# Four graph layers on 32 batches: own buffers for each batch's stages, and one recurrent chain per batch

## The chip, the cores and the metric

The kernel runs on one core of a Trainium2 chip. The core has a matrix engine (TensorE, PE in the profile, with its weight loads listed as PEld), three engines for elementwise work (VectorE = DVE, ScalarE = ACT, GpSimd = POOL) and a queue for transfers (SyncE = SP). Each engine works through its own list of instructions in order and waits at semaphores for the others. The metric is the device time of one execution in microseconds.

## The reference

The input `x` has 32 batches of 256 nodes with 256 features; `adj` is one 256 x 256 matrix of zeros and ones for all of them. Four layers follow each other, each with a residual and a normalisation of the rows:

```
x = norm(x + L0(x))      # graph attention: s1_i + s2_j, leaky relu, * adj, softmax, att @ (x W0), elu
x = norm(x + L1(x))      # q k^T * adj, rows divided by their norm, times v
x = norm(x + L2(x))      # normalised adj @ x @ W2 + bias
x = norm(x + L3(x))      # three recurrent steps with shared weights (a gated unit, GRU below):
    a  = adj @ h
    r  = sigmoid(W4 a + U3 h + b);  z = sigmoid(W3 a + U3 h + b)
    hv = tanh(W5 a + U5 (r * h) + b);  h = (1 - z) * h + z * hv
```

All is float32 to a small error: the kernel splits each operand into a high part (`_hi`) and a rest (`_lo`), and makes each product of three matmuls, hi*hi, lo*hi and hi*lo (two where `adj`, which has no rest, is one side).

## The kernel before

Batches go through in 16 groups of two (`g`, and `b` = 0, 1). Every engine's list is written out by hand: `first_turns`, then a loop whose body is `merged(turn)`, then `last_turns`. A turn works on several groups at once: in the loop layer 0 of group `turn`, layers 1 and 2 of group `turn - 1`, and the recurrent steps of groups `turn - 2` and `turn - 3`. `at(2, gate_z, 0, 1)` puts that step of group `turn - 2` at this place of the engine's list. No planner runs when the kernel is built; the order is the text.

Layers 0 to 2 of batch `b` ("the front") share one set of buffers: `hs`, `pt`, `yv`, `E`, `HB`, `Y` and the two PSUM banks of `pF[b]` ("front", lines 74 to 77) hold first what layer 0 needs, then what layers 1 and 2 need. So layer 0 of batch `(g + 1, b)` can only begin when layer 2 of `(g, b)` is nearly through: line 730 lets `x0_hi` write `hs` only after the product `u2` of the group before, and `l0_s2_rows` (405 to 412) waits until layer 2's result has left the bank (`y_ready`).

The recurrent layer takes both batches of a group as one: its state `hT` is 128 x (2 halves of the features) x 512 columns, 256 per batch. Each gate product is a matmul with a 128 x 128 piece of a weight as the standing operand and 512 columns of state streamed past it (`weighted`, 345 to 348; `gate_u3_hi`, `gate_r`, `gate_z`, `candidate_a`, `candidate_rh`). The semaphores and banks go by the half `i` of the features, not by batch: `pA[i]` ("aggregate") holds aggregation, candidate and transposed state of half `i`, `pR[i]` ("gates") the gates. Step `t + 1` needs both halves of step `t` in full, since every output half takes both input halves, so each group has one chain of dependent work: aggregate, `a_hi` / `a_lo` (ScalarE's copy and VectorE's rest), gate r, tanh (`tr`, 874), `reset` (1291), `rh_hi` / `rh_lo`, candidate, tanh (`hv`, 888), `h_gain` (1308), `h_new` (1314), `h_to_N` (559), and again.

The loads at the start are four groups on one queue (233 to 262): `load_first` (W0, the two attention vectors, `adj`, `beta`), the first two batches, `load_third` (13 transfers), `load_second` (Wq, Wk, Wv). TensorE's list begins with the transposition of `adj`, then the attention vectors (395), then a test whether `adj` has any rest (402), whose answer picks one of two copies of the whole list (703 to 709): the first product on a batch, `l0_s2_rows` (411), stands behind that test.

Of the kernel before, what the change touches and what calls it, by code (L numbers as in the profile page):

```python
# [5 lines left out]
P = 128  # L6
ALU = mybir.AluOpType
# [5 lines left out]
BG = 2  # L13
# [12 lines left out]
def four_layer_gnn_kernel(  # L26
# [24 lines left out]
    with ctx:  # L51
# [22 lines left out]
        def banks(name, columns=512):  # L74
            return [ctx.enter_context(nc.psum_tensor(f"{name}{b}", [P, columns], F32)) for b in range(BG)]

        pF, pA, pR = banks("front", 1024), banks("aggregate"), banks("gates")
# [3 lines left out]
        minus_half = sb("minus_half", [P, BG * NT])  # L81
        eps = sb("eps", [P, NT])
        eps4 = sb("eps4", [P, BG * NT])
# [11 lines left out]
        gqk = split("gqk", [P, DT, D])  # L95
        w2 = split("w2", [P, DT, D])
# [15 lines left out]
        X0 = both("X0", [P, NT, D])  # L112
        X1 = both("X1", [P, NT, D])
        X2 = both("X2", [P, NT, D])
        xT = both_split("xT", [P, DT, N])
        E = both("E", [P, NT, N])
        E2 = both("E2", [P, NT, N])
        s12 = both("s12", [P, NT, 2])
        s1x = both("s1x", [P, NT])
        products = both("products", [P, NT, 2, D])  # L120
        nmx = both("nmx", [P, 2 * NT])
        rs = both("rs", [P, 2 * NT])
        hs = both_split("hs", [P, NT, D])
# [11 lines left out]
        st3 = sb("st3", [P, BG * NT, 6])  # L135
        mv3 = sb("mv3", [P, BG * NT, 2])
        ln3 = sb("ln3", [P, 4, BG * NT])
        R, SQ = E, E2
        XB = HB


        XH = sb("XH", [P, BG * NT, D])
        XR = sb("XR", [P, BG * NT, D])
        YO = sb("YO", [P, BG * NT, D])
        hN = split("hN", [P, DT, BG * NT, P])
        hT = sb("hT", [P, DT, BG * N])
        hTs = split("hTs", [P, DT, BG * N])
        aT = split("aT", [P, DT, BG * N])
        tr = sb("tr", [P, DT, BG * N])
        tz = sb("tz", [P, DT, BG * N])  # L150
        rh = sb("rh", [P, DT, BG * N])
        rhs = split("rhs", [P, DT, BG * N])
        keep = sb("keep", [P, DT, BG * N])
        hv = sb("hv", [P, DT, BG * N])


        w3_s, w4_s, w5_s = [t[:, :, :].rearrange("p a b -> p (a b)").rearrange("p (k c) -> p k c", k=DT)
# [1509 lines left out]
```

## Time and profile before

| what | us |
|---|---|
| median of 3 runs (lowest, highest) | 1320.99 (1319.74, 1321.94) |
| the profiled execution's own time | 1319.56 |
| its span, first to last instruction | 1317.8 |
| PE busy (95% of the span), 7209 matmuls | 1250.9 |
| DVE busy (78%) | 1026.9 |
| ACT busy (64%) | 848.5 |
| POOL busy (30%) | 389.7 |

The span is what the profiler saw between the first and the last instruction; the execution's own time is 1.8 us longer. A matmul's listed duration overlaps its neighbours', since the engine is pipelined: the distance between the starts of two matmuls is what one costs. The page's 40 slices show PE at nine tenths or more from the sixth slice to the thirty-seventh, and less at both ends; PEclk, the granted share of full speed, is below full in the first four slices and in the last.

### The profile page before, as it was taken

To read this page: it belongs to the slowest core of one execution; us is meant where nothing else is said; L and a number is where in the kernel's file an instruction comes from. 1 tells how busy PE (TensorE), PEld (TensorE's weight loads), DVE (VectorE), ACT (ScalarE), POOL (GpSimd) and SP (SyncE) were. 2 spreads that over 40 slices of the span, in tenths; PEclk is the share of its full clock that TensorE was granted. 3 is DMA by queue.
4 is the path that set the end of the run, shared out by engine and by line. 5 is a ranking of instruction groups with operands and counts; after the bars stand their busy time and mean duration, and the time that the engine had idled before them with its cause. 6 is when DMAs were issued, how large, how long until landed. Compare 5 with 4: busy or idle time off the path is not lost.

```text
span 1317.8 us, 22298 instructions
## 1 busy us (share of the span) xinstructions
PE 1250.9 (95%) x7209; PEld 1079.7 (82%) x7209; DVE 1026.9 (78%) x2406; ACT 848.5 (64%) x1692; POOL 389.7 (30%) x683
## 2 busy tenths in 40 slices
PE   4578999999999999999999999999999999999895
PEld 3467888888888888888888888888888888888674
DVE  5667877888887888878788787878887787866654
ACT  3465757667575766767676676767667676765543
POOL 1333232242324223232422323242232423222200
PEclk9879999999999999999999999999999999999998
DMA  4000000000010000001000000100000010000000
GB/s 144 17 6 27 9 9 33 17 33 16 0 40 8 32 16 32 16 0 40 8 32 16 32 16 0 45 3 32 16 32 16 0 48 0 32 16 1 33 16 17
DMA packets 27120, 29.77 MB, mean 23 GB/s; under 512 B 3281, under 2 KB 22225, under 8 KB 27089
## 3 DMA queue, kind: packets, MB, share of 16 engines
q1 hardware_dynamic: 27088, 29.37, 6.8%
q8 instruction: 17, 0.28, 0.1%
q14 instruction: 15, 0.11, 0.0%
HBM read 12.59 MB, written 8.39 MB: 16 GB/s over the span
## 4 chain that ended last, share of the span: by engine, by line
PE 91%; DVE 4%; ACT 2%; issue 1%; POOL 0%; DMA 0%; SPq 0%; DVEq 0%; ACTq 0%; POOLq 0%
PE aggregate L330 27%; PE front L330 26%; PE gates L330 20%; PE gates L513 7%; PE gates L520 3%; PE front L354 3%; PE aggregate L559 3%; PE aggregate L493 1%; DVE hT L1314 1%; DVE hv L1308 1%; PE front L411 1%; DMA beta_c<-in_L_gnn_beta_dram 0%; DVE keep L1301 0%; ACT hv L888 0%; DVE products L1173 0%
## 5 line engine op out<-in xcount | busy, mean ns | idle before, releaser
L330 PE MATMUL gates<-aT_hi,w_hi 128*128 128x512 f32 x384 | 153.3, 399 | 0.0
L330 PE MATMUL gates<-aT_lo,w_hi 128*128 128x512 f32 x384 | 151.7, 395 | 0.0
L330 PE MATMUL gates<-aT_hi,w_lo 128*128 128x512 f32 x384 | 151.7, 395 | 0.0
L1535 POOL TENSOR_TENSOR ln<-mv,eps 128x2 f32<-128x2 f32 x96 | 32.3, 336 | 370.0 <-DVE mv L1157 369.8
L1291 DVE SCALAR_TENSOR_TENSOR rh<-tr,hT 128x512 f32<-128x512 f32 x96 | 76.0, 816 | 51.4 <-ACT tr L874 50.1
L874 ACT ACTIVATE tr<-gates,br 128x512 f32<-128x512 f32 x96 | 65.2, 687 | 74.9 <-PE gates L330 74.6
L794 ACT ACTIVATE X<-Y,ln 128x256 f32<-128x256 f32 x128 | 69.7, 593 | 53.2 <-POOL ln L1546 53.1
L330 PE MATMUL aggregate<-adjT_hi,hN_hi 128*128 128x256 f32 x384 | 97.2, 290 | 1.0 <-issue 0.9
L1522 POOL TENSOR_TENSOR hs_lo<-X,hs_hi 128x512 fp32r<-128x512 f32 x32 | 45.7, 1428 | 167.9 <-ACT hs_hi L717 167.9
L717 ACT ACTIVATE yv_hi<-front 128x512 fp32r<-128x512 f32 x96 | 57.4, 597 | 57.5 <-PE front L330 57.0
L330 PE MATMUL aggregate<-adjT_hi,hN_lo 128*128 128x256 f32 x384 | 94.2, 282 | 0.0
L888 ACT ACTIVATE hv<-aggregate,bh 128x512 f32<-128x512 f32 x96 | 65.9, 687 | 37.3 <-PE aggregate L330 34.5
L1148 DVE TENSOR_TENSOR rhs_lo<-rh,rhs_hi 128x512 fp32r<-128x512 f32 x96 | 65.2, 703 | 30.3 <-ACT rhs_hi L717 30.0
L330 PEld LDWEIGHTS gates<-aT_hi,w_lo 128*128 128x128 f32 x384 | 72.1, 188 | 17.4
L330 PEld LDWEIGHTS gates<-aT_hi,w_hi 128*128 128x128 f32 x384 | 72.2, 188 | 16.8
L330 PEld LDWEIGHTS gates<-aT_lo,w_hi 128*128 128x128 f32 x384 | 72.2, 188 | 16.1
L1308 DVE SCALAR_TENSOR_TENSOR hv<-tz,hv 128x512 f32<-128x512 f32 x96 | 66.1, 688 | 24.2 <-ACT hv L888 24.1
L883 ACT ACTIVATE tz<-gates,bz 128x512 f32<-128x512 f32 x96 | 63.8, 681 | 30.6 <-PE gates L330 30.6
L330 PE MATMUL aggregate<-rhs_hi,u_hi 128*128 128x512 f32 x192 | 79.4, 414 | 0.0
L1148 DVE TENSOR_TENSOR yv_lo<-front,yv_hi 128x512 fp32r<-128x512 f32 x96 | 65.9, 687 | 16.5 <-ACT yv_hi L717 14.8
L513 PE MATMUL gates<-hTs_hi,u_hi 128*128 128x512 f32 x192 | 77.8, 405 | 0.5 <-ACT hTs_hi L717 0.4
L1301 DVE SCALAR_TENSOR_TENSOR keep<-tz,hT 128x512 f32<-128x512 f32 x96 | 65.8, 698 | 15.4 <-ACT tz L883 15.4
(193 smaller groups left out, 4232.7 us busy)
## 6 DMA issues: line engine op xcount, KB each, us to landing
X<-in_x_dram SPq DMA_DIRECT2D x32, 256.0 KB, 2.7
XR<-XH SPq DMA_DIRECT2D x32, 256.0 KB, 2.4
out_dram<-YO SPq DMA_DIRECT2D x32, 256.0 KB, 2.2
tz<-in_L_gnn_w_w_dram SPq DMA_DIRECT2D x1, 512.0 KB, 6.8
tr<-in_L_gnn_w_w_dram SPq DMA_DIRECT2D x1, 512.0 KB, 7.6
rh<-in_L_gnn_w_w_dram SPq DMA_DIRECT2D x1, 512.0 KB, 8.3
hv<-in_L_gnn_W_dram SPq DMA_DIRECT2D x1, 256.0 KB, 2.8
arow<-in_L_gnn_a_dram SPq DMA_DIRECT2D x2, 128.0 KB, 3.7
```

What stands on the lines that cost most here:

```text
L330: mm = pe.matmul(o, l, r, start=start and j == 0, stop=stop and j == len(terms) - 1, skip_group_check=True)
L513: pe.matmul(pR[i][:, :], u3[w][:, k, i * P:i * P + P], hTs[0][:, k, :], start=k == 0 and w == 0, stop=False, skip_group_check=True)
L717: return act.activation(o, i, ACT.Copy)
L794: act.activation(o[k], Y[b][:, k, :], ACT.Identity, bias=ln[b][:, 3, k:k + 1], scale=ln[b][:, 1, k:k + 1]).then_inc(ready, 1)
L874: act.activation(tr[:, i, :], pR[i][:, :], ACT.Tanh, bias=br[:, i:i + 1], scale=0.5).then_inc(h[i]["r_ready"], 1)
L883: act.activation(tz[:, i, :], pR[i][:, :], ACT.Tanh, bias=bz[:, i:i + 1], scale=0.5).then_inc(h[i]["z_ready"], 1)
L888: act.activation(hv[:, i, :], pA[i][:, :], ACT.Tanh, bias=bh[:, i:i + 1]).then_inc(h[i]["hv_ready"], 1)
L1148: return dve.tensor_tensor(o, full, f32(hi), ALU.subtract)
L1291: dve.scalar_tensor_tensor(rh[:, i, :], tr[:, i, :], 1.0, hT[:, i, :], ALU.add, ALU.mult).then_inc(h[i]["rh_ready"], 1)
L1301: dve.scalar_tensor_tensor(keep[:, i, :], tz[:, i, :], -1.0, hT[:, i, :], ALU.add, ALU.mult).then_inc(h[i]["keep_ready"], 1)
L1308: dve.scalar_tensor_tensor(hv[:, i, :], tz[:, i, :], 1.0, hv[:, i, :], ALU.add, ALU.mult).then_inc(h[i]["gain_ready"], 1)
L1522: return pool.tensor_tensor(o, full, f32(hi), ALU.subtract)
```

## The change

What changes in the data:

- Layer 0 has its own buffers (`xs`, `pt`, `E`, `E2`, `Y0`, `st0`, `mv0`, `ln0`), semaphores and PSUM bank `pG[b]` ("attention"); layers 1 and 2 have theirs (`hs`, `yT`, `rel`, `SQ`, `XB`, `Y`) and bank `pF[b]` ("relation", now one bank instead of two). Layer 1's product of 512 columns (relation and values side by side) becomes two products of 256, `l1_v` and `l1_relation`.
- The recurrent layer has one chain per batch: all its buffers, semaphores and the banks `pA[b]`, `pR[b]` go by `b`. A gate matmul streams 256 columns instead of 512, so there are two where there was one. The candidate's part from `r * h` is cut into `candidate_rh_hi` and `candidate_rh_lo`, as `rh_hi` and `rh_lo` become ready. The three tanh work on 256 columns each (two instructions per batch, four per group instead of two).
- `adj` and `beta` get a load group and a semaphore of their own (`loaded_adj`), after the first two batches; `load_second` comes before `load_third`. The test of `adj` comes after the first products on two batches.
- POOL's scale and shift are one helper for all four layers; the loop begins at turn 5 for all engines (before: 3 on PE, 4 on the others), and all orders are new.

```diff
-        pF, pA, pR = banks("front", 1024), banks("aggregate"), banks("gates")
+        pG, pF, pA, pR = banks("attention"), banks("relation"), banks("aggregate"), banks("gates")
...
-        hT = sb("hT", [P, DT, BG * N])
+        hT = both("hT", [P, DT, N])
...
-                load_first(); load_x(0, 0); load_x(0, 1); load_third(); load_second(); load_x(1, 1); load_x(1, 0)
+                load_first(); load_x(0, 0); load_x(0, 1); load_adj(); load_second(); load_third(); load_x(1, 0)
...
-            def l1_rel_and_v(g, b):
-                    mm = passes(pF[b][:, i * 512:i * 512 + 512], [cut(xT[b], k, i * P, i * P + P) for k in range(DT)],
-                                [cut(yv[b], k, 0, N + D) for k in range(DT)], True, True)
+            def l1_v(g, b):
+                product(pF[b], xT[b], wv, D).then_inc(s["front_psum"], 1)
+            def l1_relation(g, b):
+                product(pF[b], xT[b], yT[b], N).then_inc(s["front_psum"], 1)
...
-            def gate_z(g, t, i):
-                pe.wait_ge(h[i]["r_ready"], 3 * g + t + 1)
-                weighted(pR[i][:, :], w34, i, (0, 1), aT, False, True).then_inc(h[i]["z_psum"], 1)
+            def gate_z(g, b, t):
+                pe.wait_ge(h[b]["r_ready"], 2 * (3 * g + t + 1))
+                product(pR[b], w34, aT[b], N, False, True).then_inc(h[b]["gate_psum"], 1)
...
-            turn_matrix("adjT"); turn_wa(); turn_flags()
+            turn_wa(); l0_s2_rows(0, 0); turn_matrix("adjT"); turn_matrix("gqk"); turn_matrix("wv")
+            l0_s2_rows(0, 1); l0_turn(0, 0); turn_matrix("u3"); l0_attend(0, 0); l0_turn(0, 1); l0_project(0, 0)
+            l0_attend(0, 1); turn_flags(); turn_matrix("w4"); l0_project(0, 1); x1_to_T(0, 0); turn_matrix("w34")
+            l0_s2_rows(1, 0); l1_y(0, 0); l1_v(0, 0); l0_s2_rows(1, 1)
...
             def x0_hi(g, b):
                 act.wait_ge(s["x_loaded"], 16 * g + 16)
-                once(act, s["front_psum"], in_bank(g - 1, "u2"))
-                copy(flat(hs[b][0]), flat(X0[b])).then_inc(s["x0_hi"], 1)
+                copy(flat(xs[b][0]), flat(X0[b])).then_inc(s["x0_hi"], 1)
...
-                act.activation(tz[:, i, :], pR[i][:, :], ACT.Tanh, bias=bz[:, i:i + 1],
-                               scale=0.5).then_inc(h[i]["z_ready"], 1)
+                for i in range(DT):
+                    act.activation(tz[b][:, i, :], pR[b][:, i * N:i * N + N], ACT.Tanh, bias=bz[:, i:i + 1],
+                                   scale=0.5).then_inc(h[b]["z_ready"], 1)
```

TensorE's list at the program's start. Before (`ident,adjN` transposes `adj`, `ident,wsum` the attention vectors, `ident,flags` is the test, `ident,s` is `l0_s2_rows`, `ident,E` is `l0_turn`, `gates<-YO,hv` and `gates<-ident,YO` are layer 1's matrices):

```order
L354 MATMUL aggregate<-ident,adjN 128x128 x4
L395 MATMUL aggregate<-ident,wsum 128x128 x4
L402 MATMUL front<-ident,flags 1x128
L705 TENSOR_LOAD flag
L706 COMPARE_AND_BRANCH
L411 MATMUL front<-ident,s 128x128 x4
L385 MATMUL gates<-YO,hv 128x256 x4
L354 MATMUL front<-ident,E 128x128 x4
L354 MATMUL gates<-ident,YO 128x128 x4
L354 MATMUL front<-ident,E 128x128 x4
```

The same place after the change (`attention` is layer 0's new bank, `relation<-ident,XR` transposes U3):

```order
L406 MATMUL aggregate<-ident,wsum 128x128 x4
L423 MATMUL attention<-ident,s 128x128 x2
L364 MATMUL aggregate<-ident,adjN 128x128 x4
L395 MATMUL gates<-YO,hv 128x256 x4
L364 MATMUL gates<-ident,YO 128x128 x4
L423 MATMUL attention<-ident,s 128x128 x2
L364 MATMUL attention<-ident,E 128x128 x4
L364 MATMUL relation<-ident,XR 128x128 x4
L345 MATMUL attention<-pt_hi,xs_hi 128x256
```

The attention vectors and the first batch's scores now come ahead of `adj`, and the test and its branch have left this place: they stand 45 and 88 rows into the list. U3 has moved ahead of the first attention product.

ScalarE's list around the end of layer 2 of the first group. Before (`yv_hi<-front` is `u2` of batch (0, 0), `hs_hi<-X` to `E<-E,rs` and `pt_hi` are layer 0 of group 1, `XH<-Y,ln` is layer 2's normalisation, `hN_hi<-XH` the recurrent layer's first copy):

```order
L717 ACTIVATE yv_hi<-front 128x2x256
L717 ACTIVATE hs_hi<-X 128x512
L749 ACTIVATE E<-front,s1x 128x256 x4
L756 ACTIVATE E,rs<-E,nmx 128x256 x2
L726 ACTIVATE w_hi<-aggregate 128x512
L756 ACTIVATE E,rs<-E,nmx 128x256 x2
L764 ACTIVATE E<-E,rs 128x256 x4
L794 ACTIVATE XH<-Y,ln 128x256 x2
L717 ACTIVATE pt_hi<-front 128x512 x2
L794 ACTIVATE XH<-Y,ln 128x256 x2
L717 ACTIVATE hN_hi<-XH 128x512
```

After (from `x1T_hi` of batch (1, 0); the first `X<-Y,ln` and `hs_hi` are layer 1's normalisation and layer 2's input of batch (0, 1); `E<-attention`, `E<-E` the elu of batch (1, 1); the second `xT_hi<-relation` is `u2` of batch (0, 1)):

```order
L779 ACTIVATE xT_hi<-relation 128x512
L850 ACTIVATE X<-Y,ln 128x256 x2
L899 ACTIVATE hs_hi<-X,dinv 128x256 x2
L836 ACTIVATE E<-attention 128x512
L850 ACTIVATE XH<-Y,ln 128x256 x2
L779 ACTIVATE yT_hi<-relation 128x512
L841 ACTIVATE E<-E 128x512
L779 ACTIVATE xT_hi<-relation 128x512
L779 ACTIVATE hN_hi<-XH 128x512
L779 ACTIVATE hs_hi<-relation 128x512
L779 ACTIVATE hT<-aggregate 128x512
L779 ACTIVATE hTs_hi<-hT 128x512
```

Before, scores, exponentials and scaling of group 1 stood between layer 2 and the recurrent layer. Now they stand earlier, the recurrent layer of batch (0, 0) begins on its own, and what stands before it is layer 1's end of the other batch and the end of layer 0 of batch (1, 1).

VectorE's list in the last group's recurrent steps, with the buffers' numbers. Before (from `hN_lo` of step 0 to `h_new` of step 1's first half):

```order
L1148 TENSOR_TENSOR hN_lo<-aggregate0,hN_hi 128x512
L1148 TENSOR_TENSOR hN_lo<-aggregate1,hN_hi 128x512
L1148 TENSOR_TENSOR hTs_lo<-hT,hTs_hi 128x1024
L1148 TENSOR_TENSOR aT_lo<-aggregate0,aT_hi 128x512
L1148 TENSOR_TENSOR aT_lo<-aggregate1,aT_hi 128x512
L1291 SCALAR_TENSOR_TENSOR rh<-tr,hT 128x512 x2
L1148 TENSOR_TENSOR rhs_lo<-rh,rhs_hi 128x512 x2
L1301 SCALAR_TENSOR_TENSOR keep<-tz,hT 128x512
L1308 SCALAR_TENSOR_TENSOR hv<-tz,hv 128x512
L1314 SCALAR_TENSOR_TENSOR hT<-keep,hv 128x512
```

After (0 and 1 are the two batches; from `hN_lo` of batch 1's step 0):

```order
L1222 TENSOR_TENSOR hN1_lo<-aggregate1,hN1_hi 128x512
L1222 TENSOR_TENSOR hTs1_lo<-hT1,hTs1_hi 128x512
L1371 SCALAR_TENSOR_TENSOR rh<-tr,hT0 128x512
L1222 TENSOR_TENSOR aT1_lo<-aggregate1,aT1_hi 128x512
L1371 SCALAR_TENSOR_TENSOR rh<-tr,hT1 128x512
L1222 TENSOR_TENSOR rhs1_lo<-rh,rhs1_hi 128x512
L1381 SCALAR_TENSOR_TENSOR keep1<-tz,hT1 128x512
L1222 TENSOR_TENSOR rhs0_lo<-rh,rhs0_hi 128x512
L1388 SCALAR_TENSOR_TENSOR hv1<-tz,hv1 128x512
L1394 SCALAR_TENSOR_TENSOR hT1<-keep1,hv1 128x512
L1381 SCALAR_TENSOR_TENSOR keep0<-tz,hT0 128x512
```

Before, all rows belong to the one chain of the group; after, the rows of two chains alternate, batch 0 one step ahead of batch 1.

## Rows read from the trace of the kernel before

**Rows 1.** Windows: length, busy us (instructions) by engine; PEclk, granted clock

```profile
0.00:94.00 94.00, 54.79 (x297) 47.24 (x298) 58.34 (x167) 45.71 (x101) 25.13 (x53) 0.87 0.18 56
...
200.00:1200.00 1000.00, 999.10 (x5851) 868.40 (x5850) 817.14 (x1906) 682.47 (x1372) 314.73 (x541) 1.00 0.06 21
1200.00:1308.00 108.00, 96.28 (x479) 77.78 (x477) 65.12 (x116) 53.50 (x87) 12.71 (x21) 0.98 0.04 15
```

**Rows 2.** Timeline of PE (start us, duration), a stretch of 512-column matmuls

```profile
659.79 0.40 PE L330 MATMUL gates<-aT_hi,w_hi 128*128 128x512 f32 x1
...
664.46 0.40 PE L330 MATMUL aggregate<-rhs_hi,u_lo 128*128 128x512 f32 x1
```

**Rows 3.** The same view, two stretches of 256-column matmuls

```profile
688.59 0.28 PE L330 MATMUL front<-pt_hi,hs_hi 128*128 128x256 f32 x1
...
691.33 0.28 PE L330 MATMUL front<-pt_hi,hs_lo 128*128 128x256 f32 x1
...
692.01 0.28 PE L330 MATMUL front<-w_lo,yv_hi 128*128 128x256 f32 x1
...
693.17 0.28 PE L330 MATMUL front<-w_hi,yv_lo 128*128 128x256 f32 x1
```

**Rows 4.** Timeline of PE from the start to the first recurrent step

```profile
15.31 1.38 PE L411 MATMUL front<-ident,s 128*128 128x128 f32 x4 [1.05 <-DVE flag L1137]
...
39.19 1.12 PE L354 MATMUL front<-ident,X 128*128 128x128 f32 x4 [4.70 <-ACT X L794]
...
72.39 0.36 PE L330 MATMUL front<-w_hi,yv_hi 128*128 128x256 f32 x1
...
94.00 0.36 PE L330 MATMUL aggregate<-adjT_hi,hN_hi 128*128 128x256 f32 x1
```

**Rows 5.** Timelines of DVE and of POOL between 74 and 94 us

```profile
78.98 0.74 DVE L1153 BATCH_NORM_STATS2 st<-Y 128x6 f32<-128x256 f32 x2
...
86.25 1.28 POOL L1522 TENSOR_TENSOR hN_lo<-XH,hN_hi 128x512 fp32r<-128x512 f32 x1 [2.54 <-ACT hN_hi L717]
```

**Rows 6.** What the first work waits for, and the loads' landing times

```profile
7.73 0.43 DVE L1077 CUSTOM_DVE_ANT_0 products<-hv,arow 128x256 f32<-128x256 f32 x1 [7.73 <-DMA beta_c<-in_L_gnn_beta_dram]
...
arow<-in_L_gnn_a_dram SPq DMA_DIRECT2D x2, 128.0 KB, 3.7
...
beta_c<-in_L_gnn_beta_dram SPq DMA_DIRECT2D x1, 0.5 KB, 5.0
```

**Rows 7.** What PE waited for from 1200 us, and the end of the run

```profile
PE aggregate L559 <- DVE hT L1314: 10.7, 10, 2.2
...
1307.48 0.66 PE L559 MATMUL aggregate<-ident,hT 128*128 128x128 f32 x4 [1.44 <-DVE hT L1314]
...
1307.34 1.52 DVE L1331 TENSOR_TENSOR YO<-aggregate,XR 128x512 f32<-128x512 f32 x2
...
1312.69 2.07 ACT L815 ACTIVATE YO<-YO,ln 128x256 f32<-128x256 f32 x4 [6.86 <-POOL ln L1556]
```

**Rows 8.** Branches of TensorE's program; DMA queues in use from 320 to 1180 us

```profile
L698 PEldq COMPARE_BRANCH  x13: 83/215/236, 261.6 to 1178.7; - x13
...
L706 PEldq COMPARE_BRANCH  x2: 93/1844/3594, 15.2 to 1307.5; - x2
...
q1 hardware_dynamic: 14864, 17.04, 6.1%
```

**Rows 9.** Groups by line: copies, low parts, tanh, and 256-column activations

```profile
L1148 DVE TENSOR_TENSOR yv_lo<-front,yv_hi 128x512 fp32r<-128x512 f32 x78 | 53.5, 686 | 3.2 <-ACT yv_hi L717 1.5
...
L883 ACT ACTIVATE tz<-gates,bz 128x512 f32<-128x512 f32 x80 | 53.1, 680 | 23.0 <-PE gates L330 23.0
...
L717 ACT ACTIVATE yv_hi<-front 128x512 fp32r<-128x512 f32 x78 | 46.6, 597 | 38.1 <-PE front L330 37.6
...
L749 ACT ACTIVATE E<-front,s1x 128x256 f32<-128x256 f32 x52 | 21.9, 476 | 31.3 <-PE front L411 31.2
...
L831 ACT ACTIVATE E<-front 128x256 f32<-128x256 f32 x52 | 19.4, 381 | 9.7 <-PE front L354 9.7
```

More of the change, by code:

```diff
@@ new lines, in first_turns @@
+                    candidate_rh_hi(1, 0, 0); gate_u3_hi(1, 1, 0); x1_to_T(2, 1); l0_attend(3, 0)
+                    candidate_rh_lo(1, 0, 0); l0_s2_rows(3, 1); candidate_a(1, 1, 0); gate_u3_lo(1, 1, 0)
+                    gate_r(1, 1, 0); l1_y(2, 1); h_to_N(1, 0, 0); l0_project(3, 0); candidate_rh_hi(1, 1, 0)
+                    gate_z(1, 1, 0); candidate_rh_lo(1, 1, 0); gate_u3_hi(1, 0, 1); aggregate(1, 0, 1, adj)
+                    l1_v(2, 1); gate_u3_lo(1, 0, 1); l2_aggregate(2, 0, adj); h_to_N(1, 1, 0); gate_r(1, 0, 1)
@@ new lines, in first_turns @@
+                    l1_relation(2, 1); l2_out(2, 0); aggregate(1, 1, 1, adj); candidate_a(1, 0, 1)
+                    l1_turn_rel(2, 1); gate_u3_hi(1, 1, 1); gate_u3_lo(1, 1, 1); candidate_rh_hi(1, 0, 1)
+                    candidate_rh_lo(1, 0, 1); gate_z(1, 0, 1); candidate_a(1, 1, 1); gate_r(1, 1, 1)
+                    l0_s2_rows(4, 0); x1_to_T(3, 0); l1_out(2, 1); h_to_N(1, 0, 1); gate_z(1, 1, 1)
+                    candidate_rh_hi(1, 1, 1); aggregate(1, 0, 2, adj); l1_y(3, 0); candidate_rh_lo(1, 1, 1)
@@ L590, in merged @@
+                    gate_u3_lo(3, 0, 0); gate_r(3, 0, 0); h_to_N(2, 1, 1); candidate_a(3, 0, 0); gate_u3_hi(2, 1, 2)
+                    aggregate(2, 1, 2, adj); gate_z(3, 0, 0)
                 def merged(turn):
@@ new lines, in merged @@
+                    at(2, h_to_N, 0, 1)
+                    at(2, candidate_a, 1, 0)
+                    at(2, gate_z, 1, 0)
+                    at(1, l0_attend, 1)
+                    at(2, aggregate, 0, 2, adj)
+                    at(2, candidate_rh_hi, 1, 0)
+                    at(2, candidate_rh_lo, 1, 0)
+                    at(0, l0_s2_rows, 0)
+                    at(2, gate_u3_hi, 0, 2)
+                    at(1, l0_project, 1)
+                    at(2, gate_u3_lo, 0, 2)
+                    at(1, l2_aggregate, 0, adj)
@@ new lines, in merged @@
+                    at(2, gate_r, 0, 2)
+                    at(2, h_to_N, 1, 0)
+                    at(2, gate_u3_hi, 1, 1)
+                    at(2, candidate_a, 0, 2)
+                    at(2, gate_z, 0, 2)
+                    at(2, candidate_rh_hi, 0, 2)
+                    at(2, aggregate, 1, 1, adj)
+                    at(1, l2_out, 0)
+                    at(1, x1_to_T, 1)
+                    at(2, candidate_rh_lo, 0, 2)
+                    at(2, gate_u3_lo, 1, 1)
+                    at(2, candidate_a, 1, 1)
@@ new lines, in merged @@
+                    at(2, gate_r, 1, 1)
+                    at(1, l1_y, 1)
+                    at(2, gate_z, 1, 1)
+                    at(0, l0_turn, 0)
+                    at(2, h_to_N, 0, 2)
+                    at(1, l1_v, 1)
+                    at(2, candidate_rh_hi, 1, 1)
+                    at(1, x3_to_T, 0)
+                    at(2, candidate_rh_lo, 1, 1)
+                    at(1, l1_relation, 1)
+                    at(1, aggregate, 0, 0, adj)
+                    at(1, gate_u3_hi, 0, 0)
@@ L1048, in _ @@
             first_turns()
[L1049 removed]
+            with act.Fori(5, G) as i:
                 merged(i)
```

1532 lines of the change are left out of this document (784 added, 748 removed).

## The prediction

> **What bounds the kernel now.** I first cut the span into windows by stage [rows 1]. From 200 to 1200 us TensorE is busy for 999 of 1000 us at the full granted clock, VectorE for 817, ScalarE for 682, POOL for 315. So in the long middle only TensorE's own work counts, and a shorter wait on another engine is worth nothing there. The first 94 us are different: 54.8 us busy at a granted clock of 0.87, so part of it ran at the lower level, 1.2 GHz, and 39.2 us were idle. From 1200 to 1308 us 11.7 us are idle. These two stretches and the last 10 us are what a new order can win.
>
> Next, TensorE's price list, by start-to-start distance, since listed durations overlap. In a stretch of 512-column matmuls [rows 2], 20 distances take 4.67 us: 0.2335 us each. For 256 columns [rows 3], 23 distances take 2.74 us (0.1191 each) and ten take 1.16 us (0.1160 each); I use 0.118.
>
> Then TensorE's timeline over the start [rows 4]. The first scores begin at 15.31, after a 1.05 us wait for the flags. Layer 0's result reaches the transposes at 39.19, after 4.70 us of idling. The last product of layer 2 has its last 12 matmuls from 72.39, so it ends near 73.8 (72.39 + 12 x 0.118). The first recurrent matmul starts at 94.00, 20.2 us later. What lies in between is seen on the other engines [rows 5]: VectorE's statistics of layer 2 begin only at 78.98, POOL's first `hN_lo` at 86.25, ending at 87.53. The order rows of ScalarE in the section on the change say why: the scores, exponentials and scaling of group 1 stand between layer 2's copy and its normalisation.
>
> The end [rows 7]: from 1200 us on TensorE waits 10.7 us, ten times, at `h_to_N` for `h_new`, at most 2.2 us each: the one chain of the last group with little beside it. After the last transposes (1307.48) residual (two times 0.76 us), statistics and normalisation of two batches end with four activations from 1312.69 to 1314.76, and the output after that; the span is 1317.8.
>
> **The change part by part.** All terms are against the profiled execution, 1319.56 us, which is 1.4 us under the median 1320.99.
>
> *Narrower matmuls.* Per group the recurrent layer issues 60 x 3 matmuls of 512 columns and layer 1 has 24, 204 in all, 3264 in 16 groups. Each becomes two of 256: 2 x 0.118 - 0.2335 = +0.0025 us, times 3264 = +8 us. With 0.1160 it is -5, with 0.1191 it is +15 [rows 2, 3]. I take +8, the mean of the stretches. Nothing hides this: TensorE is the bound where it falls.
>
> *The start.* `adj` and `beta` leave the first load group. The first work waits until 7.73 for `beta`, which takes 5.0 us to land where the attention vectors take 3.7 [rows 6]; both are issued from one queue, and I expect 2 us. `l0_s2_rows(0, 0)` no longer stands behind `adj`'s transposes, the flags and the branch; it can start near 10.6 instead of 15.31. Against this, U3's transposition and the layer 1 matrices now stand ahead of `l0_project(0, 0)`, so of these 4.7 us about 3.7 arrive at the first `x1_to_T`: 39.2 becomes about 35.5. From there to the end of layer 2 both batches took 34.6 us (39.19 to 73.8). The chain of one batch alone is, at row prices, about 9 us of its matmuls, five pairs of a copy and a low part at 0.60 + 0.69 [rows 9], 1.28 for a low part on POOL [rows 5], and statistics and normalisation, near 23 us bare; with the other batch's steps between I take 27, so layer 2 ends near 62.5. From there to the first aggregation 20.2 us become about 9, since scores and softmax of group 1 no longer stand in between, though ScalarE still does two products' copies and an elu first. Sum: 35.5 + 27 + 9, near 72 against 94.0: -22 us. The work in front is not less: counting both lists at the prices above, 36.6 us of matmuls stand before the first recurrent one before, and 39.5 after. So the gain is real TensorE time; I leave those 3 us out, since batch 1's chain starts later than batch 0's. Bounds: -10, if only the loads' and flags' part (some 4) and half of the second part hold; -32, if batch 0 meets no wait beyond its bare chain (23 for 34.6, then about 6 for 20.2, with 3.7 at the front: some 30, and 2 for the loads).
>
> *The end.* With two chains, one batch's gates stand beside the other's elementwise steps; the order rows of VectorE show them alternating. Of the 11.7 us I take back 8. Bounds -2 (the second chain ends alone) and -14 (all of it, and the lower clock of 0.98 on 108 us, some 2).
>
> *The tail.* Only one batch's residual, statistics and two of the four activations follow the last matmul: 0.76 + 1.0 + about 1 for statistics, -3. Bounds 0 and -4.
>
> *New waits in the middle.* ScalarE's tanh are cut: the six of a step on 512 columns, 680 ns each [rows 9], become twelve on 256. A 256-column activation takes 381 to 476 ns [rows 9], so a cut costs 2 x 381 - 680 = +0.08 to 2 x 476 - 680 = +0.27, and 18 cuts per turn 1.5 to 4.9 us. A turn is 917.1 us / 12 = 76.4 us long [rows 8], of which ScalarE works 0.682 x 76.4 = 52 and VectorE 62: there is room on average. But each step of a batch must now be ready within the other batch's shorter products, and `gate_z`, `candidate_rh_lo` and `l1_relation` queue everything of TensorE behind them when their copy is late. No row shows such a wait in the new order; before it is 0.9 us in 1000 [rows 1]. From below it is 0, from above two waits per turn like the shorter ones at the end (10.7 / 10 = 1.07 us [rows 7]) would be 2.1 x 11 turns = +24. I take +4, nearer to the row of the middle. POOL's common helper and the keep and scale steps lie beside this work (315 of 1000 us busy); they cost nothing unless a turn's order puts POOL last, which the same bound covers.
>
> Sum: 1319.56 + 8 - 22 - 8 - 3 + 4 = 1298.6; plus 1.4 to the median, 1300 us.
>
> **The rivals.** *Code loading.* The loop body grows: 448 matmuls per turn become 652 (448 + 204). Of TensorE's branches the back branch takes 0.215 us, 13 times, and the queues used from 320 to 1180 us show no instruction load; so the body of before is held. A jump to code that is not held takes 3.6 us, as the one at 1307.5 over the unused copy [rows 8]. If the larger body is no longer held, each of the ten jumps back (the loop now runs turns 5 to 15) costs up to 3.6 us more: +36, 1336 us, slower. It decides where the body no longer fits; nothing in the rows says where that is. That 45% more code does not fit gets a chance of 0.12.
> The Trainium skill (Runtime: NRT & Kernel Launch, section Instruction fetch mechanics) states that a taken branch whose target is outside a window of two pages of 256 instructions forces a fetch, and gives TensorE's store as 128 KiB, 2048 instructions. By the first the old body, two instructions to a matmul, would already miss each turn; the trace disagrees (0.215 us, no load). By the second the new body, an estimated 1380 instructions, would still fit. No run here shows the larger body yet.
>
> *Waits replace the idling.* The finer chains leave TensorE 1 to 1.5 us per turn behind, in 11 loop turns and four of filling some 15 to 20 us: 1300 + 11 to 16, about 1311 to 1316. For: VectorE at 82% with more, shorter steps in a fixed order. Against: 0.9 us of idling in 1000 now. Chance 0.2.
>
> *The recurrent layer does not start earlier.* If the first aggregation is held near 90 by the other batch's steps in the lists of ScalarE and VectorE, the change doesn't do what it says: -4 at the start, +8 columns, -11 at the end and tail, +4: about 1317 to 1318 with the 1.4, near no change. For: `take_x3_N` stands behind a copy for batch 1. Against: 15 fewer score and softmax rows in front. Chance 0.12.
>
> **How the numbers follow.** The forecast has 0.56, with a range of its own from 1288 to 1312. The range for 8 in 10 is 1284 to 1325: it starts with start, end and columns all near their good bounds (1300 - 16), and reaches over waits and the late start; above it lie the loading rival and an upper tail. What a measurement of this kernel can tell from no change is about 0.2%, 2.6 us. Faster by more (below 1318.3): forecast 0.54, waits 0.18, half of the late start 0.06, together 0.78. Same: 0.08, from the late start and the edges. Slower: 0.14, the loading and the waits at twice their bound.
>
> **What would show it.** Right: the first scores near 10.6, the first `x1_to_T` near 35.5, the first aggregation near 72; 256-column gate matmuls 0.118 apart; a turn of about 77 us; TensorE busy over 99% from 200 to 1200; under 4 us of waiting at `h_to_N` after 1200; some 7 us from the last transposes to the end. Wrong: an aggregation after 85; gate matmuls over 0.120 apart; instruction loads within the loop or back branches of microseconds; waits of a microsecond on a low part or a tanh that recur every turn.

## The result, and the profile after

The changed kernel takes 1283.79 us (median of 4 runs, 1282.20 to 1284.23) against 1320.37 in the same set of runs: a ratio of 0.9724, 95% interval 0.9711 to 0.9737, faster by 36.6 us. The forecast was 1300 us with a range from 1284 to 1325; the measured time lies 0.2 us below its lower end and 16 us below the forecast. The direction was right, the size was not.

Windows of the kernel after (length, busy us and instructions of PE, PEld, DVE, ACT and POOL, granted clock, DMA share, GB/s):

```profile
0.00:94.00 94.00, 66.61 (x466) 61.16 (x467) 71.91 (x217) 56.04 (x125) 28.80 (x61) 0.93 0.22 65
94.00:200.00 106.00, 106.00 (x908) 105.82 (x907) 85.80 (x212) 76.19 (x181) 34.39 (x60) 1.00 0.05 16
200.00:1200.00 1000.00, 998.34 (x8517) 996.25 (x8516) 824.01 (x1948) 716.68 (x1630) 336.68 (x570) 1.00 0.06 21
```

And of the kernel before, the one window that [rows 1] lack:

```profile
94.00:200.00 106.00, 100.63 (x586) 86.33 (x587) 83.79 (x208) 64.77 (x131) 35.55 (x65) 1.00 0.05 16
```

Against [rows 1] TensorE works 12 us more in the first 94 us, and idles no more from 94 to 200 us. In the long middle its busy share is the same, even a little lower (998.34 against 999.10). That row alone would say that the middle won nothing.

TensorE's timeline of the kernel after, at the places of [rows 4] and at the end (start, duration):

```profile
12.09 0.69 PE L423 MATMUL attention<-ident,s 128*128 128x128 f32 x2 [2.29 <-DVE s L1250]
...
37.71 0.63 PE L364 MATMUL relation<-ident,X 128*128 128x128 f32 x4 [2.42 <-ACT X L850]
...
79.97 0.29 PE L345 MATMUL aggregate<-adjT_hi,hN_hi 128*128 128x256 f32 x1
...
1273.99 0.66 PE L364 MATMUL aggregate<-ident,hT 128*128 128x128 f32 x4 [2.52 <-DVE hT L1394]
```

The first scores start at 12.09 instead of 15.31, layer 0's result arrives at 37.71 instead of 39.19, the first aggregation starts at 79.97 instead of 94.00, and the last transposes at 1273.99 instead of 1307.48; the span ends 7.7 us behind them (1281.7), before 10.3.

What TensorE waited for from 1200 us on (total, times, longest), the answer to [rows 7]:

```profile
PE aggregate L364 <- DVE hT L1394: 3.4, 5, 2.5
```

The length of a turn is the best measure of the middle, since every turn does the same work. The branch that closes TensorE's loop gives it (times, min/median/max ns, first and last start). After, then the kernels e1, e3 and e2 that are told below:

```profile
L757 PEldq COMPARE_BRANCH  x11: 76/208/233, 376.1 to 1139.5; - x11
```

```profile
L704 PEldq COMPARE_BRANCH  x13: 83/215/244, 261.4 to 1188.1; - x13
```

```profile
L698 PEldq COMPARE_BRANCH  x13: 83/215/237, 259.3 to 1171.2; - x13
```

```profile
L757 PEldq COMPARE_BRANCH  x11: 76/208/236, 375.8 to 1145.7; - x11
```

Last minus first, by 12 or 10 periods: before 76.43 us per turn [rows 8], after 76.34, e1 77.23, e3 75.99, e2 76.99. Times of experiments below are compared by ratio with the kernel before in the same set of runs; after has 0.9724 and, measured a second time, 0.9719, and distances from it are counted from between the two, 0.9722, unless said. One hundredth is 13.2 us.

### The profile page after: what moved, and what is told of

It reads as the page before. It is cut to its first block, busy times and chain, and to the rows that moved or that the text cites. A ratio compares the mean times of both kernels' runs of the same rounds, so it can differ in the third digit from the quotient of the medians.

```text
span 1281.7 us, 29343 instructions
## 1 busy us (share of the span) xinstructions
PE 1242.1 (97%) x10473; PEld 1232.3 (96%) x10473; DVE 1032.5 (81%) x2469; ACT 893.9 (70%) x2027; POOL 413.7 (32%) x714
## 4 chain that ended last, share of the span: by engine, by line
PE 92%; DVE 4%; ACT 2%; issue 1%; DMA 1%; POOL 0%; SPq 0%; ACTq 0%; DVEq 0%; POOLq 0%
PE gates L345 21%; PE relation L345 19%; PE aggregate L345 17%; PE gates L521 7%; PE aggregate L550 7%; PE attention L345 7%; PE aggregate L364 4%; PE aggregate L557 3%; PE gates L528 3%; PE relation L364 2%; PE attention L364 1%; PE attention L423 1%; DMA arow<-in_L_gnn_a_dram 0%; DVE hv L1388 0%; ACT X L850 0%
## 5 line engine op out<-in xcount | busy, mean ns | idle before, releaser
L345 PE MATMUL gates<-aT_hi,w_hi 128*128 128x256 f32 x768 | 218.3, 284 | 0.2
L345 PE MATMUL gates<-aT_lo,w_hi 128*128 128x256 f32 x768 | 214.4, 279 | 0.0
L345 PE MATMUL gates<-aT_hi,w_lo 128*128 128x256 f32 x768 | 214.4, 279 | 0.0
L345 PE MATMUL aggregate<-aT_hi,w_hi 128*128 128x256 f32 x384 | 109.9, 286 | 0.0
L345 PE MATMUL aggregate<-aT_lo,w_hi 128*128 128x256 f32 x384 | 107.3, 279 | 0.0
L345 PE MATMUL aggregate<-aT_hi,w_lo 128*128 128x256 f32 x384 | 107.2, 279 | 0.0
L521 PE MATMUL gates<-hTs_hi,u_hi 128*128 128x256 f32 x384 | 96.8, 286 | 0.0
L1630 POOL TENSOR_TENSOR ln<-ln,minus_half 128x2 f32<-128x2 f32 x128 | 92.2, 720 | 10.7
L550 PE MATMUL aggregate<-rhs_hi,u_hi 128*128 128x256 f32 x384 | 95.1, 282 | 0.0
L521 PE MATMUL gates<-hTs_hi,u_lo 128*128 128x256 f32 x384 | 94.2, 280 | 0.0
L550 PE MATMUL aggregate<-rhs_hi,u_lo 128*128 128x256 f32 x384 | 94.2, 279 | 0.0
```

Of the source, the lines that this page charges most:

```text
L345: mm = pe.matmul(o, l, r, start=start and j == 0, stop=stop and j == len(terms) - 1, skip_group_check=True)
L521: pe.matmul(pR[b][:, i * N:i * N + N], u3[w][:, k, i * P:i * P + P], hTs[b][0][:, k, :], start=i == 0 and k == 0 and w == 0, stop=False, s ...
L550: pe.matmul(pA[b][:, i * N:i * N + N], u5[w][:, k, i * P:i * P + P], rhs[b][0][:, k, :], start=False, stop=False, skip_group_check=True)
L1630: pool.tensor_tensor(small[:, 1, :], small[:, 0, :], minus_half[:, :], ALU.pow).then_inc(ready, 1)
```

## The experiments

**e1: the columns alone.** In the kernel before, `weighted`, the two `gate_u3` and `l1_rel_and_v` issue each product of 512 columns in two halves (`weighted` shown):

```diff
-                return passes(o, [cut(w, k, i * P, i * P + P) for k in ks], [cut(right, k, 0, BG * N) for k in ks],
-                              start, stop)
+                for c0 in (0, N):
+                    mm = passes(o[:, c0:c0 + N], [cut(w, k, i * P, i * P + P) for k in ks],
+                                [cut(right, k, c0, c0 + N) for k in ks], start and c0 == 0, stop)
+                return mm
```

> The kernel before, with each of its 3264 matmuls of 512 columns issued as two of 256 (recurrent layer and layer 1), orders, chains and buffers unchanged: the column term alone. Theory A (the term was sized rightly at +8 and the gain missed lies elsewhere): 1320.4 + 8 = about 1328, 256-column matmuls 0.118 us apart. Rival B (256 columns cost nothing or even gain, so that the forecast was 8 us too slow for this reason): 1316 to 1321. Rival C (two weight loads where there was one do not stay hidden): over 1335.

Measured: 1333.93 us, ratio 1.0110 (1.0095 to 1.0126). A turn grows by 77.23 - 76.43 = 0.80 us for 204 matmuls cut, 3.9 ns each instead of the 2.5 of the forecast: +13 us, between A and C. So narrower matmuls cost more than forecast, and the gain missed lies elsewhere, and is larger still. Against e1, which has matmuls of the same widths, the kernel after wins 77.23 - 76.34 = 0.89 us per turn; orders, chains and buffers differ between the two together.

**e3: a wait that no row lists.** In the kernel before, the low part that layer 2's last product waits for is computed on 64 of its 512 columns only; the rest of it is left out:

```diff
-                lo(yT[b][1], halves(pF[b][:, 0:512]), yT[b][0]).then_inc(s["part_lo"], 1)
+                lo(yT[b][1][:, :, 0:32], halves(pF[b][:, 0:512])[:, :, 0:32],
+                   yT[b][0][:, :, 0:32]).then_inc(s["part_lo"], 1)
```

The reason to try it are two pairs of rows of TensorE's timeline in the kernel before:

```profile
667.30 0.60 PE L559 MATMUL aggregate<-ident,hT 128*128 128x128 f32 x4
667.92 0.36 PE L330 MATMUL front<-w_hi,yv_hi 128*128 128x256 f32 x1
...
691.45 0.60 PE L559 MATMUL aggregate<-ident,hT 128*128 128x128 f32 x4
691.81 0.36 PE L330 MATMUL front<-w_hi,yv_hi 128*128 128x256 f32 x1
```

Both groups of four transposes are listed with 0.60 us, but the product behind them follows 0.62 us after their start in the first pair and 0.36 in the second. The listed end is modelled and covers the gap. VectorE's row shows what ended it:

```profile
667.09 0.68 DVE L1148 TENSOR_TENSOR yv_lo<-front,yv_hi 128x512 fp32r<-128x512 f32 x1
```

It ends at 667.77, and `l2_out` starts at 667.92.

> The kernel before, with the low part of layer 2's aggregation computed on 64 of its 512 columns only (the rest of that low part is left out), so that VectorE has it ready about 0.45 us earlier; nothing else changes. In the trace of before TensorE starts the product on it 0.27 and 0.15 us late in each loop turn, though the rows list no idle time there. Theory A (these waits are real and were the 6 us that the change won in the middle): 0.4 x 13 turns = -5, about 1315. Rival B (TensorE busy for 999 of 1000 us means that nothing is to be won there): within 1 us of 1320.4.

Measured: 1312.96 us, ratio 0.9950 (0.9937 to 0.9964), 7.6 us faster. A turn is 0.44 us shorter, and the same place reads:

```profile
664.70 0.60 PE L559 MATMUL aggregate<-ident,hT 128*128 128x128 f32 x4
665.05 0.37 PE L330 MATMUL front<-w_hi,yv_hi 128*128 128x256 f32 x1
```

0.35 us, with the listed 0.60 unchanged. e1, which keeps the old order, has two such waits, one per batch (0.61 and 0.51 us where 0.35 is the bare distance):

```profile
671.50 0.60 PE L565 MATMUL aggregate<-ident,hT 128*128 128x128 f32 x4
672.11 0.36 PE L330 MATMUL front<-w_hi,yv_hi 128*128 128x256 f32 x1
...
673.59 0.60 PE L565 MATMUL aggregate<-ident,hT 128*128 128x128 f32 x4
674.10 0.36 PE L330 MATMUL front<-w_hi,yv_hi 128*128 128x256 f32 x1
```

Theory A holds: the middle of the kernel before had time to win while TensorE was listed as busy for 999 of 1000 us.

**e2: such a wait put back.** In the kernel after, the answering place has 0.35 us too:

```profile
690.54 0.60 PE L364 MATMUL aggregate<-ident,hT 128*128 128x128 f32 x4
690.89 0.37 PE L345 MATMUL relation<-w_hi,xT_hi 128*128 128x256 f32 x1
```

In TensorE's loop the product is moved ahead of `candidate_a`, so that less lies between it and the aggregation it follows from:

```diff
                     at(3, gate_z, 1, 2)
-                    at(3, candidate_a, 1, 2)
                     at(2, h_to_N, 0, 0)
                     at(2, l2_out, 1)
+                    at(3, candidate_a, 1, 2)
```

> The kernel after, with one place of TensorE's loop changed: layer 2's last product of batch 1 stands two lines earlier, so that only gate_z and the transposes (1.42 + 0.44 us) lie between the aggregation and the product on its low part, as in the kernel before, instead of these and candidate_a (3.3 us). In the trace of after the low part is ready 2.4 us after the last matmul of the aggregation and the new state some 1.8 us after it. Theory A (short waits that the busy share does not show are what the middle of before lost): two waits per turn of together 0.4 to 0.6 us, 11 turns, +5 to +6: about 1289, TensorE's busy share from 200 to 1200 us still over 99.5%. Rival B (such waits are taken back later in the same turn): within 1 us of 1283.8.

Measured: 1290.44 us, ratio 0.9777 (0.9765 to 0.9790), 7.3 us slower than after. The place now reads:

```profile
691.22 0.28 PE L345 MATMUL gates<-aT_hi,w_lo 128*128 128x256 f32 x1
691.69 0.66 PE L364 MATMUL aggregate<-ident,hT 128*128 128x128 f32 x4 [0.19 <-DVE hT L1394]
692.38 0.36 PE L345 MATMUL relation<-w_hi,xT_hi 128*128 128x256 f32 x1
```

The transposes start 0.47 us after the matmul ahead of them instead of 0.118, and the product 0.69 us after the transposes instead of 0.35: together 0.69, and a turn grows by 0.65 us. Only 0.19 of that is listed as idle; TensorE's busy time from 200 to 1200 us is still 995.96, 2.4 us less than in after, while the run is 7.3 us longer. One place in the order of one engine costs that much, and the busy row shows a third of it.

**e6: the order at the start without the buffers.** In the kernel before, statistics, normalisation and the first aggregation of group 0 are moved ahead of layer 0 of group 1 (TensorE's lines; ScalarE's and VectorE's lists likewise):

```diff
-                    l2_out(0, 1); l2_out(0, 0); l0_s2_rows(1, 1); turn_matrix("u5"); l0_s2_rows(1, 0); l0_turn(1, 0)
-                    l0_turn(1, 1); l0_attend(1, 0); l0_attend(1, 1); l0_project(1, 0); x3_to_T(0, 1); x3_to_T(0, 0)
-                    l0_project(1, 1); aggregate(0, 0, 0, adj); aggregate(0, 0, 1, adj); gate_u3_hi(0, 0)
+                    l2_out(0, 1); l2_out(0, 0); l0_s2_rows(1, 1); turn_matrix("u5"); l0_s2_rows(1, 0)
+                    x3_to_T(0, 1); x3_to_T(0, 0); aggregate(0, 0, 0, adj); aggregate(0, 0, 1, adj); gate_u3_hi(0, 0)
+                    l0_turn(1, 0); l0_turn(1, 1); l0_attend(1, 0); l0_attend(1, 1); l0_project(1, 0); l0_project(1, 1)
```

> The kernel before, with only the order at the start changed on TensorE, ScalarE and VectorE: layer 2's statistics, normalisation and the first aggregation of group 0 stand ahead of the softmax and products of layer 0 of group 1; buffers, banks and the one chain per group stay. Theory A (the gain of 24 us at the start needs both: own buffers, so that group 1's layer 0 fills TensorE while group 0 goes through layers 1 and 2, and one batch's chain): the first aggregation at about 84 instead of 94, but what stood in front of it now waits behind, total -2 to -6, about 1316. Rival B (the order alone did it): first aggregation near 80 and the total 15 or more lower, 1305 or less. Rival C (the moved work is missed at once): 1320 or more.

Measured: 1326.12 us, ratio 1.0048 (1.0036 to 1.0061): slower, rival C. The aggregation comes as early as A said, and the windows show where that went:

```profile
84.27 0.55 PE L330 MATMUL aggregate<-adjT_hi,hN_hi 128*128 128x256 f32 x1 [1.38 <-POOL hN_lo L1524]
...
94.00:200.00 106.00, 95.51 (x563) 82.67 (x562) 82.74 (x199) 63.62 (x129) 31.30 (x53) 0.97 0.05 16
```

From 94 to 200 us TensorE idles 10.5 us instead of 5.4: group 1 arrives later. Here an earlier first aggregation is worth nothing by itself; what counts is the work that TensorE has beside it.

**e10: the buffers without that order.** In the kernel after, all steps of group 1 stand behind layer 2 of group 0 again, in the lists of four engines (TensorE's, shortened; names alone):

```diff
-  l1_y(0, 1); l0_turn(1, 0); l1_out(0, 0); l1_v(0, 1); l0_attend(1, 0); l1_relation(0, 1); l0_project(1, 0)
+  l1_y(0, 1); l1_out(0, 0); l1_v(0, 1); l1_relation(0, 1)
...
+  l2_out(0, 1); l0_s2_rows(1, 0); l0_s2_rows(1, 1); l0_turn(1, 0); l0_attend(1, 0); l0_project(1, 0)
+  l0_turn(1, 1); l0_attend(1, 1); x1_to_T(1, 0); l0_project(1, 1); l1_y(1, 0); l1_v(1, 0); aggregate(0, 0, 0, adj)
```

> The kernel after, with all steps of group 1 at the start held behind layer 2 of group 0 on TensorE, ScalarE, VectorE and GpSimd, which is what sharing buffers and a bank forced in the kernel before; own buffers, loads, the late test and the chains by batch stay. Theory A (what the buffers of its own allow, layer 0 of group 1 beside layers 1 and 2 of group 0, is most of the 24 us won at the start): TensorE idles between 50 and 100 us, first aggregation back at about 90, +15 to +22, 1299 to 1306. Rival B (loads, the late test and one batch's shorter chain are most of it): less than +8, under 1292.

Measured: 1323.71 us, ratio 1.0027 (1.0013 to 1.0040): the whole gain is gone, some 40 us, and not 15 to 22. TensorE's windows:

```profile
0.00:94.00 94.00, 48.51 (x265) 41.51 (x265) 55.17 (x164) 38.33 (x86) 20.13 (x44) 0.79 0.20 59
94.00:200.00 106.00, 95.53 (x749) 94.02 (x750) 72.32 (x179) 66.96 (x152) 25.86 (x46) 0.91 0.04 11
```

The first aggregation starts only at 121.13 us, later than before the change (94.00). The order made for the run goes further back than the old one: in TensorE's list the aggregation stands behind layer 0 of group 1 and behind layer 1's first two products of batch (1, 0) as well, where the kernel before had it ahead of those products. In this order buffers, loads, late test and chains win nothing in all; what layer 0 of group 1 beside layers 1 and 2 of group 0 is worth by itself is not read from a run that overshoots. Neither an earlier aggregation without the buffers (e6) nor the buffers without the overlap (e10) won anything.

**e4: the loads as before.** In the kernel after:

```diff
-                load_first(); load_x(0, 0); load_x(0, 1); load_adj(); load_second(); load_third(); load_x(1, 0)
+                load_first(); load_adj(); load_x(0, 0); load_x(0, 1); load_third(); load_second(); load_x(1, 0)
```

and the first work waits for `loaded_adj` too.

> The kernel after, with the loads at the start as in the kernel before: adj and beta right behind the first group and waited for by the first work, the batches behind them, load_third ahead of load_second; every order on the other engines stays. Theory A (the loads are worth the 2 us that the forecast gave them, and Wq, Wk, Wv behind 13 transfers are late for the layer 1 matrices): 2 to 5 us slower than after, 1286 to 1289. Rival B (the start is bound by the chain of one batch, whose first wait is only moved): within 1 us of 1283.8.

Measured: 1289.17 us, ratio 0.9772 (0.9759 to 0.9785), 6.6 us slower than after. The first scores are only 0.5 us later (12.62); what is late is the first matrix of layer 1, for which all of TensorE's list waits (in after this wait is not listed):

```profile
PE gates L395 <- DMA YO<-in_L_gnn_Wv_dram: 4.8, 1, 4.8
```

So the delay shows where `load_second` stands behind `load_third`, which the forecast's sum did not name; the part that it did name, the first work without `beta`, is small: that work starts at 7.10 us in after, 7.63 in e4 and 7.73 before.

**e5: the test first.** In the kernel after, `turn_matrix("adjT"); turn_wa(); turn_flags()` and the branch stand ahead of the first scores again, with ScalarE's and VectorE's lists to match; the loads stay as in after.

> The kernel after, with adj's transposition, the test for its rest and the branch ahead of the first products, as in the kernel before (on TensorE, ScalarE and VectorE); loads and everything behind stay. Theory A (the test held the first scores back by some 4 us before): first scores at 16 to 18 us instead of 12.1, since adj now arrives late, total +3 to +5, 1287 to 1289. Rival B (TensorE's start has slack for that): within 1 us of 1283.8.

Measured: 1286.92 us, ratio 0.9753 (0.9738 to 0.9767), 4.1 us slower than after; the scores start at 17.08:

```profile
17.08 0.68 PE L422 MATMUL attention<-ident,s 128*128 128x128 f32 x2 [1.05 <-DVE flag L1211]
```

The test costs time where it stands first, but this may be more than it cost before: `adj` now lands behind the batches, and the scores come later than in the kernel before (15.31). Neither e4 nor e5 gives the price of one part of the start by itself.

**e9: the last group in lock step.** In the kernel after, each step of batch 1 follows the same step of batch 0 in the last group, and both chains begin only after the group before has ended (TensorE's, ScalarE's and VectorE's last turn; one place of TensorE's shown, shortened):

```diff
-  h_to_N(G - 1, 0, 0); gate_z(G - 2, 1, 2); candidate_rh_hi(G - 2, 1, 2); ...; aggregate(G - 1, 0, 1, adj)
+  aggregate(G - 1, 0, 0, adj); aggregate(G - 1, 1, 0, adj); gate_u3_hi(G - 1, 0, 0); gate_u3_hi(G - 1, 1, 0)
```

> The kernel after, with the last group's steps in lock step: its two chains stay separate by batch, but on TensorE, ScalarE and VectorE each step of batch 0 is followed by the same step of batch 1, and both begin after the group before has ended; the rest stays. Theory A (the end won its 12 us because the orders set the two chains one step apart, so that one multiplies while the other is at its elementwise steps): most of that comes back, waits at the transposes of the new state, +8 to +15, about 1295. Rival B (cutting the one chain of 512 columns into two is enough, whatever the order): within 3 us of 1283.8.

Measured: 1305.50 us, ratio 0.9895 (0.9880 to 0.9910), 22.8 us slower than after, beyond A's 8 to 15. TensorE's waits from 1200 us:

```profile
PE aggregate L364 <- DVE hT L1383: 10.6, 8, 3.4
PE aggregate L345 <- ACT hN_hi L768: 4.0, 3, 1.5
PE aggregate L364 <- DVE YO L1398: 0.9, 1, 0.9
...
1250.00:1310.00 60.00, 40.08 (x292) 38.39 (x292) 24.42 (x45) 20.80 (x43) 2.48 (x8) 0.83 0.03 10
```

The granted clock falls to 0.83 in that stretch. The edit did two things, and the waits divide by them. The last group's first aggregation starts at 1229.31 (in after at 1207.50); of the 10.6 us of waiting for the new state 5.0 lie ahead of it, where the group before ends with nothing beside it, and 5.6 behind it, where the two chains go in lock step; of the 4.0 us for `hN_hi`, 1.5 and 2.5. In after all such waits from 1200 us are 3.4. So two chains in lock step do not fill TensorE, and neither does a last group that begins late; how the 22.8 us divide, the lower clock included, no run separates.

**e8: the clock at the start.** In the kernel after, TensorE transposes the identity into a bank that is not in use where it would idle (161 times; the results are not used):

```diff
-            turn_wa(); l0_s2_rows(0, 0); turn_matrix("adjT"); turn_matrix("gqk"); turn_matrix("wv")
+            keep(40, pF[1][:, 0:P]); turn_wa(); keep(20, pF[1][:, 0:P]); l0_s2_rows(0, 0); turn_matrix("adjT")
...
```

`keep(n, bank)` is n such transposes.

> The kernel after, with TensorE's idle stretches before 45 us filled by transposes of the identity into a bank that is not in use (161 of them, their results unused). In the trace of after the matmuls from 13.4 to 26.9 and from 40.6 to 48.8 us start 0.213 us apart, at the lower granted clock, and the busy share ahead of both is low. Theory A (the clock falls because TensorE idles, and the matmuls of layers 0 and 1 at the lower clock stand on the path of the first batch): the filled kernel has them 0.118 apart and is 2 to 4 us faster, 1280 to 1282. Rival B (the fillers delay real work or the slow stretches lie beside other waits): within 1 us of 1283.8 or slower.

Measured: 1281.17 us, ratio 0.9708 (0.9695 to 0.9722). The windows of after and of e8 over the same stretch:

```profile
13.00:27.00 14.00, 10.14 (x41) 8.08 (x40) 11.23 (x35) 9.18 (x24) 1.50 (x2) 0.76 0.40 108
...
40.00:49.00 9.00, 6.39 (x31) 5.95 (x32) 6.38 (x25) 4.94 (x12) 1.43 (x5) 0.62 0.04 13
```

```profile
13.00:27.00 14.00, 11.46 (x93) 10.56 (x92) 12.54 (x36) 9.65 (x24) 2.34 (x3) 1.00 0.38 112
...
40.00:49.00 9.00, 6.82 (x54) 5.93 (x52) 7.94 (x29) 7.46 (x18) 1.53 (x6) 1.00 0.00 1
...
76.79 0.29 PE L345 MATMUL aggregate<-adjT_hi,hN_hi 128*128 128x256 f32 x1
```

The granted clock stays at 1.00, and the first aggregation moves from 79.97 to 76.79. Since the intervals of the two ratios overlap, both kernels ran again side by side:

> The kernel after, unchanged, beside the next run: 1283.8 again.

> The kernel with TensorE's idle stretches at the start filled, a second time, beside the kernel after itself, because its first ratio (0.9708, interval 0.9695 to 0.9722) and that of after (0.9724, 0.9711 to 0.9737) overlap. Theory A: 2 to 3 us below after. Rival B: the same as after within 1 us.

Measured: after 1281.94 us, ratio 0.9719 (0.9706 to 0.9731); e8 1279.57 us, ratio 0.9693 (0.9681 to 0.9706). In this set every run of e8 is faster than every run of after. Twice 2 to 3 us in the same direction: the fastest kernel of this study. Where the clock is low without the filling differs from run to run: the second trace of after has 0.76 again from 13 to 27 us, but 0.95 from 40 to 49, and its first aggregation at 78.07; the second of e8 has 1.00 in both and 76.77.

**e7: a loop body of two turns.** In the kernel after, on TensorE alone:

```diff
-                with pe.Fori(5, G) as i:
+                with pe.Fori(5, G - 1, 2) as i:
                     merged(i)
+                    merged(i + 1)
+                merged(G - 1)
```

> The kernel after, with two turns in the body of TensorE's loop (5 passes of two turns, 1304 matmuls each, then one turn by itself); the order of every instruction stays. It puts the rival of the forecast (code loading) to the test where the body is twice as large. Theory A (the body of one turn is held, and one of two turns is not, so that each of the 4 jumps back waits for a load): instruction loads between 380 and 1140 us, branches of 3 to 4 us instead of 0.21, and 4 x 3.3 = +13 us, about 1297. Rival B (instructions are fetched ahead whatever the size of the body): within 2 us of 1283.8, branches of 0.2 us.

Measured: 1293.17 us, ratio 0.9807 (0.9791 to 0.9823), 11.6 us slower than after by the ratio of its own set (0.9719). Its branch, and the DMA queues from 380 to 1140 us:

```profile
L757 PEldq COMPARE_BRANCH  x5: 83/3650/4041, 451.8 to 1070.2; - x5
...
q8 instruction: 59, 0.97, 0.5%
```

Four jumps back at 3.3 to 4.0 us each, with 59 instruction loads in the stretch. Between the matmuls beside the jumps TensorE loses 1.5 to 2.2 us each, 7.4 in all, about half of the branches' own time; the matmuls go on for nearly 2 us after a branch begins (the first gap is from 453.64 us, the branch from 451.76). The profiled execution is the fastest of the four (1290.60). In the kernel after no instruction load falls into that stretch.

## Why the prediction was right and wrong

**The middle: wrong, and this is the step that failed.** The forecast added +8 for the columns and +4 for new waits, 0.75 us per turn; it came out at 76.34 - 76.43 = -0.09 per turn. Over 16 turns that is 13 of the 16 us between forecast and result. Two terms were off, in opposite directions:
- New waits: "from below it is 0", because TensorE is listed as busy for 999.1 of 1000 us [rows 1]. That reading failed. The old order itself had waits that the listed durations cover; e3 takes 0.44 us of them out of each turn, e2 puts 0.65 into the new order. Against e1, which has the new matmuls in the old order, the kernel after is 0.89 us per turn shorter: -14, where the sum had +4. The prediction's premise, "a shorter wait on another engine is worth nothing there", is what e3 refutes: a shorter step of VectorE won 7.6 us. The range's lower end, 1284, was made up of start, end and columns; with this term's floor at zero it had no room for what came.
- Columns: +13 (e1), not +8, within the bounds of -5 and +15. The price was the mean of two stretches [rows 3]; the longer one alone (0.1191) gives +15 and was nearer.

Of the 0.89 us, the two waits at the place of e3 are 0.42 (0.26 and 0.16 in e1, none in after), some 6.7 us over 16 turns; that much is shown to be waits. Of the rest, 0.34 lies in the 592 matmuls of 256 columns of a turn, whose starts are 120.4 ns apart on average in e1 and 119.8 in after (counted from the two traces). It is spread thinly, and no run tells why; this stays open.

**The start: right in its sum by luck, wrong inside.** Forecast -22. The aggregation is 14.0 us earlier, 2.9 us more work stands in front of it (39.5 against 36.6, from the prediction), and the 5.4 us of idling from 94 to 200 us are gone: together 22.3. A count of work agrees: by 200 us TensorE has begun 1371 matmuls in after and 1176 in e1, which has the same widths; 195 more, at 0.118 us an estimated 23 us. But the scores came at 12.1, not 10.6, and the aggregation at 80, not near 72: the sum 35.5 + 27 + 9 measured 37.7 + 30 + 12 (layer 2's last product of batch (0, 0) starts at 66.41 and ends near 68), each of its three parts too short. What the sum left out, the 2.9 us more in front and the stretch behind the aggregation, made up for it. e6 and e10 show why the moment of the first aggregation was the wrong thing to forecast: it can be had at 84 with no gain. The forecast's 2 us for the loads were 0.6 where it looked for them (the first work at 7.10 instead of 7.73); the order of `load_second`, which it left out, mattered more (e4).

**The end: right in size.** Waits at `h_to_N` 3.4 us instead of 10.7, -7.3 against a forecast of -8. That one batch multiplies while the other is at its elementwise steps is part of the cause (e9: 5.6 us of waits in lock step); that batch 0 of the last group begins beside the group before is another part, which the prediction did not name (its first aggregation starts at 1207.50; before the change it started at 1248.10, behind the last transposes of that group at 1244.33). The tail is 7.7 instead of 10.3 us, -2.6 against -3. Start, end, tail and 1.4 us for the middle add up to 33.6 of the 36.1 us between the two profiled executions; the granted clock from 1200 us to the last transposes, 0.98 before and 1.00 after, is some 2 us by the prediction's own estimate, which it had in a bound and not in its sum.

**The rivals.** Waits in place of the idling and a late start did not come. Code loading did not come either: branch and queue read as in [rows 8] with 652 matmuls per turn, and e7 shows where its point lies, between 652 and 1304 matmuls in the body, with the price per branch that the prediction named (3.3 to 4.0 against 3.6 us). The Trainium skill (Runtime: NRT & Kernel Launch, section Instruction fetch mechanics) gives TensorE's store as 2048 instructions; by an estimate of two to a matmul one turn (1304) fits and two (2608) do not, and the traces agree with that (no load in the loop of after, 59 in that of e7). They disagree with the same section's window of two pages of 256, by which the body of one turn would miss as well (0.21 us a jump, no load).

The cut tanh cost what their upper bound said (464 to 479 ns each, 2 x 474 - 680 = +0.27 us a pair) and no time: ScalarE waits for TensorE there.

## What to carry to other kernels

A busy share of 99.9% of an engine whose listed ends are modelled did not mean that nothing was to be won: compare the distance from one start to the next at the same pair of instructions, and the length of a loop turn with the sum of its matmuls' prices. Never give a term for "new waits" a floor of zero before the old order's own waits are counted that way. And forecast a start by the work that the bounding engine has done by a later moment, not by when one chosen instruction begins.

## What the runs showed of the hardware

- Listed durations of TensorE covered waits of up to 0.27 us: four transposes are listed with 0.60 us whether the next product starts 0.35 or 0.62 us after them (e3).
- The granted clock fell to the lower level (1.2 GHz) in parts of the start, after stretches with idle gaps, and stayed at 1.00 when the gaps were filled with unused transposes (from 13 to 27 us 0.76 in both traces of after and 1.00 in both of e8; from 40 to 49 us 0.62 and 0.95 against 1.00 and 1.00); the gain was 2 to 3 us.
- A loop body of 1304 matmuls paid 3.3 to 4.0 us at each jump back, of which TensorE's matmuls felt 1.5 to 2.2 (e7); one of 652 paid 0.21 (after).
- Cutting a 512-column matmul in two cost 3.9 ns on average in this stream (e1), more than the 2.5 by the two stretches of [rows 2] and [rows 3].
